# Two expert networks: a ring of four row buffers, and the next tile's transposes in the middle of TensorE's step

### What does this kernel compute?

```
# layer 0, 8 experts, hidden width 341 (padded to 384), each token goes to its two best experts
gates = top-2 of softmax(flat @ router_w.T), normalised
h   = silu(x @ w1[e].T) * (x @ w3[e].T)
out = sum over the two experts of gate * (h @ w2[e].T)
# layer 1, 8 experts, hidden width 512, each token goes to its best expert while that has room
hmid = relu(buf[e] @ w1[e] + b1[e])
ybuf = hmid @ w2[e] + b2[e]
y    = ybuf[expert, position] * probability * kept
```

### What was edited?

The row buffers `xt` become four instead of two, and the load of a tile waits for the ids and the transposes of the tile four before instead of two before. The space comes from `g32[3]`, which now shares the memory of `sg[0]` (`g32[3]` is used in stage D alone, `sg` in stage B alone). In TensorE's step the transposes of tile i+1 move from the head to behind the up products of blocks 0 and 1 and the transposes of tile i-2; both loads of an expert number into a register now stand at the head of the step. ScalarE's and VectorE's part of the split moves from the head of their steps to behind block 1, and so does VectorE's gating of tile i-2.

```diff
--- before.py
+++ after.py
@@ -309,11 +309,11 @@
         cacc = tC([PIX])
 
         tB = carve(work)
-        xt = [tB([QT, ROW]) for _ in range(2)]
+        xt = [tB([QT, ROW]) for _ in range(4)]
         xh = [tB([TILE], F16) for _ in range(2)]
         xl = [tB([TILE], F16) for _ in range(2)]
         sg = [tB([TILE]) for _ in range(2)]
-        g32 = [tB([TILE]) for _ in range(4)]
+        g32 = [tB([TILE]) for _ in range(3)] + [sg[0]]
         gh = [tB([NJ1, TILE], F16) for _ in range(2)]
         gl = [tB([NJ1, TILE], F16) for _ in range(2)]
         ysb = tB([TILE])
@@ -469,20 +469,20 @@
                     sp.wait_ge(sem(f"{before}scattered_rows{k}"), 16 * NT * choices // 2)
 
                 def load_tile(i):
-                    if some(i.b * 2 - 2):
-                        sp.wait_ge(sem(p + "ids_copied"), i.b * 2 - 2)
+                    if some(i.b * 2 - 6):
+                        sp.wait_ge(sem(p + "ids_copied"), i.b * 2 - 6)
                     apart(sp)
-                    if some(i.b - 1):
-                        sp.wait_ge(sem(p + "xt_done"), i.b - 1)
+                    if some(i.b - 3):
+                        sp.wait_ge(sem(p + "xt_done"), i.b - 3)
                     apart(sp)
                     row = sp.value_load(tab_i[0:1, 0, bass.ds(i.b, 1)], min_val=0, max_val=SLOTS - TILE)
-                    sp.dma_start(xt[i.u], slots[bass.ds(row, TILE), :].rearrange("(q p) c -> p q c", p=P)).then_inc(sem(f"{p}xt_loaded{i.u}"), 16)
-
-                for k in range(2):
-                    load_tile(Img(0, k))
-                with sp.Fori(1, n // 2) as q:
-                    for k in range(2):
-                        load_tile(Img(q, k))
+                    sp.dma_start(xt[i.v], slots[bass.ds(row, TILE), :].rearrange("(q p) c -> p q c", p=P)).then_inc(sem(f"{p}xt_loaded{i.v}"), 16)
+
+                for k in range(4):
+                    load_tile(Img(0, k, 4))
+                with sp.Fori(1, n // 4) as q:
+                    for k in range(4):
+                        load_tile(Img(q, k, 4))
 
             sp.wait_ge(sem("A_conv_done2"), IMAGES)
             sp.dma_start(cw, parked).then_inc(sem("parked"), 16)
@@ -593,13 +593,13 @@
             def tile_step(p, i, n, dst, limit):
                 if live(i, n):
 
-                    pool_e.wait_ge(sem(f"{p}xt_loaded{i.u}"), i.h * 16 + 16)
+                    pool_e.wait_ge(sem(f"{p}xt_loaded{i.v}"), i.w * 16 + 16)
                     apart(pool_e)
                     if some(i.w):
                         pool_e.wait_ge(sem(f"{p}scattered{i.v}"), i.w * (16 * QT))
                     apart(pool_e)
-                    pool_e.tensor_copy(idg[i.v][:, :, 0:1].bitcast(I32), xt[i.u][:, :, C:C + 1]).then_inc(sem(p + "ids_copied"), 1)
-                    pool_e.tensor_copy(idg[i.v][:, :, 1:2], xt[i.u][:, :, C + 1:C + 2]).then_inc(sem(p + "ids_copied"), 1)
+                    pool_e.tensor_copy(idg[i.v][:, :, 0:1].bitcast(I32), xt[i.v][:, :, C:C + 1]).then_inc(sem(p + "ids_copied"), 1)
+                    pool_e.tensor_copy(idg[i.v][:, :, 1:2], xt[i.v][:, :, C + 1:C + 2]).then_inc(sem(p + "ids_copied"), 1)
                 old = i + (-2)
                 if live(old, n):
                     pool_e.wait_ge(sem(p + "ids_copied"), old.b * 2 + 2)
@@ -848,25 +848,28 @@
 
                 def step(i):
                     nxt, old, older = i + 1, i + (-1), i + (-2)
-                    if live(nxt, n):
-                        pe.wait_ge(sem(f"{p}xt_loaded{nxt.u}"), nxt.h * 16 + 16)
-                        if some(nxt.b - 1):
-                            pe.wait_ge(sem(p + "xl_done"), nxt.b - 1)
-                        turn(tbank[nxt.u], [xt[nxt.u][:, qq, 0:C] for qq in range(QT)]).then_inc(sem(p + "xt_done"), 1)
                     if live(i, n):
                         e = pe.value_load(tab_i[0:1, 1, bass.ds(i.b, 1)], min_val=0, max_val=E - 1)
+                    if live(old, n):
+                        f = pe.value_load(tab_i[0:1, 1, bass.ds(old.b, 1)], min_val=0, max_val=E - 1)
+                    if live(i, n):
                         pe.wait_ge(sem(p + "xl_done"), i.b + 1)
                         up(i, 0, e)
+                        up(i, 1, e)
                     if live(older, n):
                         pe.wait_ge(sem(p + "y_copied"), older.b + 1)
                         if some(older.b):
                             pe.wait_ge(sem(p + "yt_ready"), older.b)
                         turn(ytbank, [ysb[:, qq * P:(qq + 1) * P] for qq in range(QT)]).then_inc(sem(p + "yt_done"), 1)
+                    if live(nxt, n):
+                        pe.wait_ge(sem(f"{p}xt_loaded{nxt.v}"), nxt.w * 16 + 16)
+                        if some(nxt.b - 1):
+                            pe.wait_ge(sem(p + "xl_done"), nxt.b - 1)
+                        turn(tbank[nxt.u], [xt[nxt.v][:, qq, 0:C] for qq in range(QT)]).then_inc(sem(p + "xt_done"), 1)
                     if live(i, n):
-                        for j in range(1, nj):
+                        for j in range(2, nj):
                             up(i, j, e)
                     if live(old, n):
-                        f = pe.value_load(tab_i[0:1, 1, bass.ds(old.b, 1)], min_val=0, max_val=E - 1)
                         pe.wait_ge(sem(p + "gl_done"), (old.b + 1) * nj)
                         if some(old.b):
                             pe.wait_ge(sem(p + "y_copied"), old.b)
@@ -1072,15 +1075,12 @@
                             f = act.value_load(tab_i[0:1, 1, bass.ds(older.b, 1)], min_val=0, max_val=E - 1)
                             act.activation(ysb, psum[:, 6, :], ACT.Identity, scale=out_scale,
                                            bias=vecs[:, bass.ds(f + VEC["fb2"], 1)]).then_inc(sem(p + "y_copied"), 1)
-                    if live(nxt, n):
-                        act.wait_ge(sem(p + "xt_done"), nxt.b + 1)
-                        if some((nxt.b - 1) * nj):
-                            act.wait_ge(sem(p + "up_done"), (nxt.b - 1) * nj)
-                        act.activation(xh[nxt.u], psum[:, nxt.u, :], ACT.Copy).then_inc(sem(p + "xh_done"), 1)
-                    if live(i, n):
-                        if not gated:
-                            e = act.value_load(tab_i[0:1, 1, bass.ds(i.b, 1)], min_val=0, max_val=E - 1)
-                        for j in range(nj):
+                    if live(i, n) and not gated:
+                        e = act.value_load(tab_i[0:1, 1, bass.ds(i.b, 1)], min_val=0, max_val=E - 1)
+                    for j in range(nj):
+                        if j == 2:
+                            take_x(nxt)
+                        if live(i, n):
                             c = i.b * nj + j
                             m = (i.u * nj + j) % nb
                             act.wait_ge(sem(p + "up_done"), c + 1)
@@ -1095,8 +1095,15 @@
                                     act.wait_ge(sem(p + "gl_done"), c + 1 - nj)
                                 act.activation(g32[j], psum[:, 2 + m, :], ACT.Relu,
                                                bias=b1s[:, bass.ds(e * nj + j, 1)]).then_inc(sem(p + "up_read"), 1)
-                        if gated:
-                            high(i, nj - 1, i.b * nj + nj - 1)
+                    if live(i, n) and gated:
+                        high(i, nj - 1, i.b * nj + nj - 1)
+
+                def take_x(nxt):
+                    if live(nxt, n):
+                        act.wait_ge(sem(p + "xt_done"), nxt.b + 1)
+                        if some((nxt.b - 1) * nj):
+                            act.wait_ge(sem(p + "up_done"), (nxt.b - 1) * nj)
+                        act.activation(xh[nxt.u], psum[:, nxt.u, :], ACT.Copy).then_inc(sem(p + "xh_done"), 1)
 
                 def high(i, j, c):
                     act.wait_ge(sem(p + "g_done"), c + 1)
@@ -1661,10 +1668,10 @@
 
                 def step(i):
                     nxt, older = i + 1, i + (-2)
-                    if live(nxt, n):
-                        dve.wait_ge(sem(p + "xh_done"), nxt.b + 1)
-                        dve.tensor_tensor(xl[nxt.u], psum[:, nxt.u, :], xh[nxt.u], ALU.subtract).then_inc(sem(p + "xl_done"), 1)
                     for j in range(nj):
+                        if j == 2:
+                            split_x(nxt)
+                            gate_rows(older)
                         if live(i, n):
                             c = i.b * nj + j
                             m = (i.u * nj + j) % 2
@@ -1684,16 +1691,23 @@
                                 dve.tensor_copy(gh[i.u][:, j, :], g32[j]).then_inc(sem("dve_steps"), 1)
                                 dve.wait_ge(sem("dve_steps"), L.step())
                                 low(i, j)
-                        if j == 0 and live(older, n):
-                            dve.wait_ge(sem(p + "yt_done"), older.b + 1)
-                            dve.wait_ge(sem(p + "ids_copied"), older.b * 2 + 2)
-                            last = older + (-2)
```

(19 more changed lines are left out.)

### Where does the old version spend its time?

The page is one execution under the profiler, slowest core; times in us unless marked ns, Lnnn a source line. Parts: engine busy times, 40 slices in busy tenths (PEclk is TensorE's granted clock), DMA queues, the critical chain, the costliest instruction groups (busy, mean ns, idle before and its releaser), DMA issues.

```text
span 2530.8 us, 39768 instructions
## 1 busy us (share of the span) xinstructions
PE 1850.5 (73%) x8630; PEld 970.6 (38%) x8631; DVE 1499.0 (59%) x5297; ACT 1020.8 (40%) x1718; POOL 1003.1 (40%) x1180
## 2 busy tenths in 40 slices
PE   0487776777767754999999994988888856888823
PEld 0343332333333322444444442554554433444412
DVE  2766554555545543777677773555555545777768
ACT  0433232332323322666666663434333323555411
POOL 0002344333443343665565564133333323665510
PEclk9788888788887876999999997988888867999955
DMA  9200101001010013222222222111111003222134
GB/s 269 78 17 26 35 33 34 27 26 34 32 34 28 18 39 79 70 67 68 69 65 69 67 69 59 56 51 50 50 51 50 16 16 87 67 68 65 46 116 149
DMA packets 180056, 148.97 MB, mean 59 GB/s; under 512 B 19302, under 2 KB 161822, under 8 KB 179960
## 3 DMA queue, kind: packets, MB, share of 16 engines
q1 hardware_dynamic: 153336, 98.05, 13.8%
q0 software_dynamic: 26624, 49.93, 5.6%
HBM read 76.00 MB, written 77.34 MB: 61 GB/s over the span
## 4 chain that ended last, share of the span: by engine, by line
PE 29%; issue 26%; DVE 16%; another core or an unknown queue 12%; ACT 7%; SPq 5%; DMA 3%; POOL 2%; ACTq 1%; DVEq 0%; POOLq 0%
PE banks L892 7%; PE banks L694 5%; PE banks L695 5%; PE banks L696 5%; PE banks L689 3%; ACT work L980 3%; PE banks L707 3%; SPq L478 2%; SPq L407 1%; DVE small L1282 1%; DMA work<-slot_rows 1%; SPq L479 1%; POOL ffn_rows L609 1%; DVE small L1167 1%
## 5 line engine op out<-in xcount | busy, mean ns | idle before, releaser
L609 POOL DMA_INDIRECT ffn_rows<-work x448 | 469.4, 1048 | 354.2 <-issue 201.8
L588 POOL DMA_INDIRECT slot_rows<-work,small x384 | 387.2, 1008 | 543.8 <-DVE small L1454 422.1
L689 PE MATMUL banks<-small,work 128*128 128x128 f32 x1920 | 301.2, 295 | 276.5 <-ACT work L980 87.9
L689 PEld LDWEIGHTS banks<-small,work 128*128 128x128 f32 x1920 | 242.5, 152 | 385.1 <-issue 187.5
L892 PE MATMUL banks<-work 128*128 128x512 f32 x576 | 301.3, 671 | 0.9 <-DVE work L1716 0.9
L694 PE MATMUL banks<-work,wb_h 128*128 128x512 f16 x648 | 247.2, 382 | 29.9 <-issue 17.7
L1660 DVE TENSOR_TENSOR work<-work 128x512 f16<-128x512 f32 x376 | 259.0, 689 | 12.6
L695 PE MATMUL banks<-work,wb_h 128*128 128x512 f16 x648 | 245.8, 379 | 0.0
L696 PE MATMUL banks<-work,wb_l 128*128 128x512 f16 x648 | 245.8, 379 | 0.0
L694 PE MATMUL banks<-work,wa_h 128*128 128x512 f16 x576 | 241.0, 418 | 3.5 <-ACT work L1011 3.2
L695 PE MATMUL banks<-work,wa_h 128*128 128x512 f16 x576 | 241.4, 419 | 0.0
(11 more groups left out here) (243 smaller groups left out, 2987.7 us busy)
## 6 DMA issues: line engine op xcount, KB each, us to landing
work<-slot_rows SPq DMA_DIRECT2D x112, 264.0 KB
work<-ffn_rows SPq DMA_DIRECT2D x48, 512.0 KB, 4.2
ffn_rows<-small SPq DMA_DIRECT2D x32, 256.0 KB, 3.8
work<-in_x SPq DMA_DIRECT2D x16, 512.0 KB, 3.3
out_image<-work SPq DMA_DIRECT2D x16, 512.0 KB, 2.6
ffn_rows<-work POOLq DMA_INDIRECT x448
slot_rows<-work,small POOLq DMA_INDIRECT x384
slot_rows<-small SPq DMA_DIRECT2D x17, 264.0 KB, 4.0
```

The costliest lines, as they stand in the source:

```text
L588: pool_e.indirect_dma_start(slots, bass.IndirectOffsetOnAxis(ap=slot_i[:, row_buffer(p, i, k), tt:tt + 1], axis=0), rows[row_buffer(p, i, ...
L609: pool_e.indirect_dma_start(dst, bass.IndirectOffsetOnAxis(ap=idg[old.v][:, qq, 0:1].bitcast(I32), axis=0), yt[old.u][:, qq, :], None, bou ...
L689: last = pe.transpose(dst[:, tt * P:(tt + 1) * P], x, ident)
```

### How long did it take before?

| | us |
|---|---|
| device time, median of 3 runs | 2282.22 |
| lowest to highest | 2279.48 to 2284.02 |
| span of the profiled execution | 2530.8 |
| of it PE busy | 1850.5 (73%) |
| DVE busy | 1499.0 (59%) |
| ACT busy | 1020.8 (40%) |
| POOL busy | 1003.1 (40%) |
| PE busy in 980 to 1560 us (stage B) | 514.21 of 580 |
| PE busy in 2080 to 2440 us (stage D) | 267.46 of 360 |

### What was predicted before the run?

TensorE was taken to bound both stages, with gaps. From 2282 us, 26 us (stage D) and 13 us (stage B) came off and 11 us for register loads was added: 2254 us, range 2232 to 2277 us.

### Faster or slower?

Faster: a run takes 3.8% less time than it did.

| | before | changed |
|---|---|---|
| device time, median of 4 runs, us | 2283.12 | 2195.37 |
| lowest to highest | 2279.48 to 2284.44 | 2193.06 to 2200.6 |
| ratio (95% interval) | 1 | 0.9619 (0.9605 to 0.9634) |

The account below looks back on a forecast made before the run.

Parts of the forecast that it names:

- The wait for rows is a loop of GpSimd's copy, load and transposes, and not bandwidth: Stage D: TensorE's wait for the next tile's rows, 21.6 us in 250 us, comes from a loop of 7.40 us steps.
- The issue gap behind the transposes stays as it is: TensorE's step: the 0.40 us of issue that followed the transposes was expected to remain.
- Two register loads side by side cost 11 us: Head of TensorE's step, queue empty: both register loads together add about 0.1 us a step, 11 us over 112 steps.
- 26 us from the wait for rows in D, and some 6 of 13 us from it in B: Four buffers remove the row wait: 26 us in D; in B, 5.0 us in 500, within a joint 13 us.
- The moved transposes fill the wait for VectorE's product: Stage B: transposes between blocks 1 and 2 fill the 6.6 us wait for the gating product, within a joint 13 us.
- GpSimd's scatters as the next limit: Stage D, slower case: scatters take over and eat the 39 us won, loads cost 45 us: about 2300 us; slower 0.09.

### Why the prediction had the direction right and the size wrong

**Main cause of the outcome.** Some 71 of the 88 us come from rows that now land in time. In the kernel before, the rows of the next tile landed late, and a late row cost TensorE more than the wait itself: its sequencer (the part that works through the program and hands matmuls to the array's queue) stood at the wait, the queue was empty or nearly so when the rows came, and the register load of the expert number behind the four short transposes then lay open. With four row buffers instead of two as the only change the time fell from 2286.2 to 2215.5 us, ratio 0.9707 (0.968 to 0.9733), and gaps ahead of and behind the transposes in stage B fell from 39.6 us in 66 steps to none. The move of the transposes, with that of ScalarE's and VectorE's work, adds the rest: with both it is 2195.4 us.

**The wait for rows is a loop of GpSimd's copy, load and transposes, and not bandwidth.** Right. The load of a tile waited for GpSimd's copy, and that stood behind four scatters of about 1.3 us each. With nothing changed but that copy, put between the second and the third scatter, the kernel before took 2215.5 us with its two buffers, as much as with four. DMA bandwidth was no limit: the changed kernel moves rows faster, 77 GB/s at a DMA share of 0.27 in stage B, against 66 GB/s at 0.22 in 1000 to 1500 us before. The Trainium skill, page "Perfetto Trace Analysis", section "Optimization Strategy", says that a bubble which repeats on the engine that should be saturated can mean that there isn't enough SBUF or PSUM for the next tile, with the buffer count as an example. Here both four buffers (2215.5 us) and the earlier copy with two (2215.5 us) take the wait for rows away in stage B, so the number of buffers was a remedy, not the only one.

**The issue gap behind the transposes stays as it is.** This is the step that failed. The prediction took 0.4 us of issue behind the transposes as a cost of each step that remains, and added 11 us for the second register load beside it. By starts of matmuls this gap was 28.6 us in 66 steps of B and 20.0 us in 34 steps of D, the largest loss of all in B; over the 72 and 40 steps of the stages that is, as an estimate, 31 and 24 us. It needed late rows and the load's place behind the transposes together. With four buffers alone, and the register load left between the transposes and the up products, it is zero in B and 1.5 us in 32 steps of D. In the kernel before, the record at the sequencer's wait for the rows (line 854) stands at 1202.8 us, the load ran at 1203.0 us, behind the transposes' own start at 1202.88, and the next matmul came at 1203.93. The last matmul ahead of them had started at 1202.66, so the array lost nothing ahead of the transposes in this step; the sequencer had lost its lead, and the load behind them showed:

```profile
L854 PEldq ALU_OP  x1: 36/36/36, 1202.8 to 1202.8; - x1
```

```profile
L857 PEldq TENSOR_LOAD <-small x1: 300/300/300, 1203.0 to 1203.0; - x1
```

```profile
1202.66 0.38 PE L696 MATMUL banks<-work,wb_l 128*128 128x512 f16 x1
...
1202.88 0.63 PE L689 MATMUL banks<-small,work 128*128 128x128 f32 x4
...
1203.93 0.39 PE L694 MATMUL banks<-work,wb_h 128*128 128x512 f16 x1 [0.42 <-issue]
```

With four buffers as the only change, the same load ran at 1002.3 us, 0.7 us ahead of its transposes at 1002.98, and the next matmul followed these without a gap, at 1003.42:

```profile
L857 PEldq TENSOR_LOAD <-small x1: 303/303/303, 1002.3 to 1002.3; - x1
```

The prediction also took TensorE's queue to be empty at the head of a step. In the changed kernel the two loads of a step run at 1002.2 and 1002.9 us, while the down products of the step before are still to run, and the first matmul of the step comes at 1004.35 us, directly behind the last down product:

```profile
L852 PEldq TENSOR_LOAD <-small x1: 320/320/320, 1002.2 to 1002.2; - x1
```

```profile
L854 PEldq TENSOR_LOAD <-small x1: 301/301/301, 1002.9 to 1002.9; - x1
```

The Trainium skill, page "TensorE: Matmul & The Clock Gate", section "Step-by-step: what each phase is for", says that the sequencer takes up the next instruction as soon as it has committed one to the engine, without waiting for it to finish. The trace agrees: the sequencer is 2.1 us ahead of the array in this step of the changed kernel.

**Two register loads side by side cost 11 us.** Wrong, they cost nothing that can be measured once the rows are early: with four buffers, the kernel took 2215.5 us with the loads where they were and 2216.6 us with both at the head. One load more in each of 112 steps, behind the transposes of the changed kernel, gave 2197.6 us, 2.3 us more, with ranges that overlap. Only with late rows does the place matter: with both loads at the head and two buffers the kernel took 2253.5 us, 1.25% less than before, while its wait ahead of the transposes grew from 11.0 us in 66 steps of B to 19.3 us in 60.

**26 us from the wait for rows in D, and some 6 of 13 us from it in B.** The prediction expected these gains over the whole stages, from the waits of TensorE that the profile names. Too small, even for the wait alone. The waits view counts idle time from a modelled end 0.16 us behind the start of the next matmul in a full queue, so each wait reads 0.16 us short: 21.6 us in 250 us of D are 26.3 us by starts, in 29 gaps, and with the gaps that the view doesn't name 28.8 us. Together with the issue gap, the late rows cost 39.6 us in 66 steps of B and 48.8 us in 34 steps of D. Four buffers alone took 45 us off B (547.9 to 502.9 us) and 25.5 us off D (300.3 to 274.8 us). In D part of it came back at once as a new wait: TensorE reaches the transposes of the results before ScalarE has copied these out, which costs 24.0 us in 32 steps with four buffers alone.

**The moved transposes fill the wait for VectorE's product.** The prediction took this wait in B as 6.6 us in 500 us, from the waits view. Right that it goes, mis-sized: by starts there are 20.9 us between matmuls in 500 us, since gaps below 0.16 us are hidden by the modelled end and longer ones shortened. With four buffers alone, 16.0 us in 440 us of B stood between matmuls; with the move as well none. On top of four buffers the move took 18 us off stage B (502.9 to 485.0 us) and 8 us off D (274.8 to 267.2 us), where the results' transposes now stand behind two blocks instead of one and wait 18.5 us in 35 steps; as a whole it measured 20 us.

**The two parts overlap.** The prediction didn't see it. Each part alone takes away most of what the late rows cost: four buffers alone took about 71 us off, the new order of the engines' work and of the register loads with two buffers 68 us, and both 88 us, not 139. With the new order and two buffers the rows were still late in 29 of some 65 steps of B, but cost 12.4 us there in 440 us, as against 39.6 us in 500 us before.

**GpSimd's scatters as the next limit.** Not seen. The prediction had them take over as the limit in stage D in its way to a slower kernel. GpSimd is busy 289 of 400 us in stage B of the changed kernel and 146 of 220 us in stage D, and the one wait of TensorE left in D is for ScalarE.

### What carries over to other kernels?

A semaphore wait that uses up the lead of TensorE's sequencer over its array can cost its own time and also what the sequencer does right behind it, so an "issue" gap that follows a wait goes with the wait; look for it before the cost is booked as fixed. Count gaps from start to start in a steady stretch, as idle time behind pipelined matmuls read short here by 0.16 us for each gap. When two edits aim at the same wait, the second one is worth only what the first leaves; here a reordering of a copy, without any buffer, was worth as much as doubling them.

### What did the runs show of the hardware?

A register load on TensorE's sequencer took 0.30 us, and with the operations around it about 0.6 us (1202.9 to 1203.6 us in the kernel before). It was wholly hidden where the sequencer had a lead of 1.8 to 2.1 us, about nine 512-column matmuls with their weight loads, and also where it stood 0.7 us ahead of the transposes (four buffers alone); it showed as 0.4 us where the sequencer had no lead. Two groups of four transposes in a row and the change to matmuls took 0.88 us in the changed kernel, 0.11 us for each transpose.
